# Latent attention: turning the first third of the probabilities in its own step, and giving the first two heads' maxima one by one

## The chip, the cores and the metric

The kernel runs on one core of a Trainium2 chip. The metric is the device time of the whole kernel in microseconds; the kernel holds four layers, and the change touches one stage of the first.

## The reference, cut to what matters

The stage computes causal attention for 32 sequences of 256 tokens, with 8 query heads that share 2 key heads of latent width 32.

```python
q = (x @ wq).reshape(Bq, Tq, N_KV, N_REP, HEAD_DIM)     # N_KV = 2, N_REP = 4
k_lat = (x @ wk_down).reshape(Bq, Tq, N_KV, D_LAT)      # D_LAT = 32
v_lat = (x @ wv_down).reshape(Bq, Tq, N_KV, D_LAT)
k = jnp.einsum('bkhl,ld->bkhd', k_lat, wk_up)
v = jnp.einsum('bkhl,ld->bkhd', v_lat, wv_up)
scores = jnp.einsum('bqhrd,bkhd->bhrqk', q, k) * scale
scores = jnp.where(causal, scores, jnp.finfo(scores.dtype).min)
probs = jax.nn.softmax(scores, axis=-1)
y = jnp.einsum('bhrqk,bkhd->bqhrd', probs, v)
return y.reshape(Bq, Tq, N_HEADS * HEAD_DIM) @ wo
```

## The kernel before

A step `g` is one key head of one sequence: four query heads, each with 128x128 scores for the first half of the queries and 128x256 for the second. `latent_attention` is called twice, with 32 steps each; two sequences (four steps) make a round. In a step TensorE computes the scores into four PSUM banks, VectorE takes the negated row maxima, ScalarE the exponentials with their row sums. The probabilities are then turned (transposed) on TensorE in three thirds of four blocks through two PSUM banks that alternate, copied to SBUF by ScalarE (the first third, `lead_sb`) and VectorE (the other two, `turned_sb`), and multiplied with the values (`pe_mix`). The software pipeline has turning one step and mixing two steps behind the scores; even slots also hold the spreading of the inverse sums and a query projection, odd slots the output, the value and a key projection. Each engine takes its work in the order of its program, and the scores of a step wait until all exponentials of the step before are done.

Of the kernel before, what the change touches and what calls it, by code (L numbers as in the profile page):

```python
# [23 lines left out]
ALU = mybir.AluOpType  # L24
ACT = mybir.ActivationFunctionType
AX = mybir.AxisListType

P = 128
B, T = 32, 256
# [329 lines left out]
def there(i, n, per, rounds):  # L359

    return not isinstance(i, int) or 0 <= i * per + n < rounds * per
# [181 lines left out]
def latent_attention(nc, ps, m, w, first_pair, pairs, move, weights):  # L543


    S = STEPS
    W = 3 * P
    with ExitStack() as mem:
# [5 lines left out]
        pr, nm, pt = buf("probs", P, 2, 4, W), buf("minus_max", P, 2, 2, 2, 2), buf("probs_t", P, 2, 4, W)  # L554
# [4 lines left out]
        def here(i, n, per):  # L559
            return there(i, n, per, pairs)  # L560

        def blocks(x, g, t):
            return x[:, g % 2].rearrange("p h w -> p (h w)")[:, 4 * t * P:4 * (t + 1) * P]

        def pe_scores(pe, i, g):

            u, c = g % 4 // 2, g % 2
            pe.wait_ge(*S["exps"].at(i, g - 1))
            if c == 0:
                pe.wait_ge(*S["k_sb"].at(i, g // 2))  # L570
                pe.wait_ge(*S["q_sb"].at(i, g // 2))
            for r in range(4):
                rows = slice(32 * r, 32 * r + 32)
                pe.matmul(ps[:, r, P:W], qt[rows, u, c, P:T], kt[rows, u, c, :], start=True, stop=False)
            for r in range(4):
                rows = slice(32 * r, 32 * r + 32)
                pe.matmul(ps[:, r, 0:P], qt[rows, u, c, 0:P], kt[rows, u, c, 0:P], start=False, stop=False)
            for s in range(2):
                for e in range(2):
                    rows = slice(64 * e, 64 * e + 64)  # L580
                    for h in range(2):
                        mm = pe.matmul(bank(ps, 2 * s + e, 3, P)[64 * h:64 * h + 64, ::2], one[rows, rows],  # L582
                                       hide[rows, h:h + 1].to_broadcast([64, 2, P]), start=False, stop=True)
                mm.then_inc(*S["scores"].inc)

        def pe_turn(pe, i, g, t):
            if t == 0 and not here(i, g + 1, 4):
                pe.wait_ge(*S["exps"].at(i, g))
            if t == 2:
                pe.wait_ge(*S["lead_sb"].at(i, g))  # L590
            else:
                pe.wait_ge(*S["turned_sb"].at(i, 2 * (g - 1) + t))
            for k in range(4):
                mm = pe.transpose(ps[:, 4 + (g + t) % 2, k * P:(k + 1) * P], blocks(pr, g, t)[:, k * P:(k + 1) * P],
                                  m["ident"][:])
            mm.then_inc(*S["turned"].inc)
# [29 lines left out]
        def pe_project(pe, i, n, w, name):  # L626
            for c in range(2):
                mm = pe.matmul(ps[:, 7, c * T:(c + 1) * T], w(c), xf[:, n % 2], start=True, stop=True)
            mm.then_inc(*S[name].inc)
# [7 lines left out]
        def pe_v(pe, i, n):  # L637
            for tb in range(2):
# [1 line left out]
                               start=True, stop=True)  # L640
            mm.then_inc(*S["v_ps"].inc)

        names = dict(copied=2, scores=8, rowmax=8, exps=4, turned=12, lead_sb=4, turned_sb=8, mixed=4, rowsum=2, widened=2, spread=2,
                     spread_sb=2, attended=2, q_ps=2, q_sb=2, k_ps=2, k_sb=2, v_ps=2, v_sb=2, o_ps=2, o_sb=2)
        with Stage(pairs, **names), Stage(1, moved0=TOK), nc.Block() as block:
            @block.tensor
            def _(pe):
                def slot(i, g):
                    u = g // 2
                    if here(i, g - 2, 4):  # L650
                        pe_mix(pe, i, g - 2)
                    if here(i, g, 4):
                        pe_scores(pe, i, g)
                    if here(i, g - 1, 4):
                        pe_turn(pe, i, g - 1, 0)
                    if g % 2 == 0 and here(i, u - 1, 2):
                        pe_spread(pe, i, u - 1)
                    if g % 2 == 1:
                        if here(i, u + 1, 2):
                            pe.wait_ge(*S["q_sb"].at(i, u + 1))  # L660
                        if here(i, u - 1, 2):
                            pe_out(pe, i, u - 1)
                        if here(i, u + 1, 2):
                            pe_v(pe, i, u + 1)
                    if here(i, g - 1, 4):
                        pe_turn(pe, i, g - 1, 1)
                        pe_turn(pe, i, g - 1, 2)
                    if g % 2 == 0 and here(i, u + 1, 2):
                        if here(i, u - 1, 2):
                            pe.wait_ge(*S["spread_sb"].at(i, u - 1))  # L670
                        else:
                            pe.wait_ge(*S["k_sb"].at(i, u + 1))
                        pe_project(pe, i, u + 1, lambda c: wq[:, c], "q_ps")
                    if g % 2 == 1 and here(i, u + 2, 2):
                        pe.wait_ge(*S["copied"].at(i, u + 2))
                        pe.wait_ge(*S["v_sb"].at(i, u + 1))
                        pe.wait_ge(*S["o_sb"].at(i, u - 1))
                        pe_project(pe, i, u + 2, lambda c: wk[:, c].rearrange("p r l -> p (r l)"), "k_ps")

                written_out(pairs, 1, 1, lambda i: [slot(i, g) for g in range(4)])  # L680

            @block.gpsimd
# [32 lines left out]
            @block.scalar  # L715
            def _(act):
                act.preload_act_table_set("exp_and_others")

                def exps(i, g):
                    u, c = g % 4 // 2, g % 2  # L720
                    act.wait_ge(*S["turned"].at(i, 3 * (g - 2) + 2))
                    if c == 0:
                        act.wait_ge(*S["rowsum"].at(i, g // 2 - 2))
                    for s in range(2):
                        act.wait_ge(*S["rowmax"].at(i, 2 * g + s))
                        for e in range(2):
                            for qb in range(2):
                                span = slice(qb * P, P + qb * T)
                                head = 4 * c + 2 * s + e
                                last = act.activation(pr[:, g % 2, 2 * s + e, span], ps[:, 2 * s + e, span], ACT.Exp,  # L730
                                                      bias=nm[:, g % 2, s, qb, e:e + 1],
                                                      accum_out=sums[:, u, qb, head:head + 1])
                    last.then_inc(*S["exps"].inc)

                def slot(i, g):
                    u = g // 2
                    if g % 2 == 0 and here(i, u + 1, 2):
                        act.wait_ge(*S["k_ps"].at(i, u + 1))
                        act.activation(kt[:, 1 - u], bank(ps, 7, 2, T), ACT.Copy).then_inc(*S["k_sb"].inc)
                    if g % 2 == 1 and here(i, u + 1, 2):  # L740
                        act.wait_ge(*S["q_ps"].at(i, u + 1))
                        act.activation(qt[:, 1 - u], bank(ps, 7, 2, T), ACT.Copy).then_inc(*S["q_sb"].inc)
                    if here(i, g - 1, 4):
                        act.wait_ge(*S["turned"].at(i, 3 * (g - 1)))
                        act.wait_ge(*S["mixed"].at(i, g - 3))
                        act.activation(blocks(pt, g - 1, 0), ps[:, 4 + (g - 1) % 2], ACT.Copy).then_inc(*S["lead_sb"].inc)
                    if here(i, g, 4):
                        exps(i, g)

                written_out(pairs, 1, 1, lambda i: [slot(i, g) for g in range(4)])  # L750

            @block.vector
            def _(dve):
                def rowmax(i, g, s):
                    dve.wait_ge(*S["scores"].at(i, 2 * g + s))
                    dve.wait_ge(*S["exps"].at(i, g - 2))
                    for qb in range(2):
                        last = dve.tensor_reduce(nm[:, g % 2, s, qb], ps[:, 2 * s:2 * s + 2, qb * P:P + qb * T], AX.X,  # L758
                                                 ALU.max, negate=True)
                    last.then_inc(*S["rowmax"].inc)  # L760

                def turned(i, g, t):
                    dve.wait_ge(*S["turned"].at(i, 3 * g + t))
# [4 lines left out]
                def slot(i, g):  # L768
                    u = g // 2
                    if g % 2 == 0 and here(i, u - 1, 2):  # L770
                        dve.wait_ge(*S["exps"].at(i, g - 1))
                        dve.wait_ge(*S["widened"].at(i, u - 2))
                        dve.reciprocal(rs[:], sums[:, 1 - u]).then_inc(*S["rowsum"].inc)
                    if g % 2 == 1 and here(i, u - 1, 2):
# [1944 lines left out]
```

## Time and profile before

| what | value |
|---|---|
| time, median of 3 | 2833.56 us (2832.0 to 2837.6) |
| profiled execution, its own time / span of its profile | 2835.26 us / 2833.5 us |
| exponentials of the stage (line 730), first and last start | 106.9 us to 647.0 us (another stage lies between the two calls) |
| granted TensorE clock, 107 to 300 us / 440 to 648 us | 0.99 / 0.95 |
| busy from 107 to 300 us: PE / DVE / ACT / POOL | 172.14 / 133.94 / 136.18 / 72.91 us of 193.00 |

PE is TensorE's matmuls, PEld its weight loads, DVE VectorE, ACT ScalarE, POOL GpSimd. In a line of the timeline the first number is the start in us from the beginning of the span, the second how long the group lasted, and the bracket gives how long the engine was idle before it and what ended that wait. An engine that waits in the timeline was released by the line named.

### The profile page before, as it was taken

The numbers are of one execution on the slowest core, as the hardware profiler recorded it, in microseconds if no ns is written. First come the engines' busy times: TensorE is split into PE (matmuls) and PEld (weight loads), VectorE is DVE, ScalarE is ACT, GpSimd is POOL, SyncE is SP. The second block draws the span as 40 slices with busy tenths as digits, with TensorE's granted clock in tenths as the row PEclk, the third lists the DMA queues.
The fourth block names the chain that finished last, engine by engine and source line by source line (L and its number), as shares of the span: only waits on it lengthen the run. The fifth ranks groups of instructions, "written<-read, shape, count | busy, mean of one in ns | idle before, by whom it ended". The sixth has DMA issues, their size and how long they took to land. (4 is left out here: it accounts for less than half of the span.)

```text
span 2833.5 us, 61506 instructions
## 1 busy us (share of the span) xinstructions
PE 2590.6 (91%) x21708; PEld 1733.8 (61%) x21708; DVE 2148.7 (76%) x3970; ACT 1946.9 (69%) x5552; POOL 1114.5 (39%) x1268
## 2 busy tenths in 40 slices
PE   6699898997889989779899999998999999999898
PEld 3476896764654434345567777776446777777643
DVE  4577564776776779767689999996448999999676
ACT  4477565776754544364389999997448999999744
POOL 0244343430004634330065556553216555555431
PEclk9799998997999999889999999999999999999999
DMA  4200120000000000030000000000000000000000
GB/s 150 79 24 24 53 72 28 24 25 8 9 17 1 1 0 1 23 72 1 29 2 2 2 2 2 2 2 21 1 9 2 2 2 2 2 2 2 2 26 34
DMA packets 83168, 53.89 MB, mean 19 GB/s; under 512 B 28848, under 2 KB 75568, under 8 KB 82864
## 3 DMA queue, kind: packets, MB, share of 16 engines
q1 hardware_dynamic: 78768, 41.56, 5.2%
q0 software_dynamic: 4096, 8.40, 1.0%
q8 instruction: 176, 2.88, 0.4%
q14 instruction: 128, 1.05, 0.1%
HBM read 31.59 MB, written 18.35 MB: 18 GB/s over the span
## 5 line engine op out<-in xcount | busy, mean ns | idle before, releaser
L2319 ACT ACTIVATE probs<-banks,minus_max,rnorm 128x128 f32<-128x128 f32 x1024 | 460.1, 469 | 4.3 <-DVE minus_max L2415 4.3
L2222 POOL TENSOR_TENSOR qk_cross<-qk_raw,rope_scaled 128x512 f32<-128x512 f32 x256 | 326.1, 1275 | 12.9 <-ACT qk_raw L2352 0.3
L2188 PE MATMUL banks<-weights,hf 128*128 128x512 f32 x512 | 278.0, 626 | 5.0 <-ACT kt L2348 5.0
L2232 POOL TENSOR_TENSOR qk_rot<-qk_rot,rnorm 128x512 f32<-128x512 f32 x128 | 133.5, 1043 | 285.7 <-DVE qk_rot L2448 285.3
L2319 ACT ACTIVATION_READ_ACCUMULATOR probs<-banks,minus_max,rnorm 128x1 f32 x1024 | 223.2, 218 | 0.0
L2395 DVE COPY probs_t<-banks 128x512 f32<-128x512 f32 x256 | 175.7, 686 | 46.0 <-PE banks L2154 45.4
L2154 PEld LDWEIGHTS banks<-ident,probs 128*128 128x128 f32 x1024 | 126.8, 140 | 136.7 <-issue 132.9
L730 ACT ACTIVATE probs<-banks,minus_max 128x128 f32<-128x128 f32 (+1 forms) x512 | 206.6, 438 | 5.2 <-DVE minus_max L758 5.0
L2441 DVE TENSOR_TENSOR qk_rot<-qk_raw,rope_scaled 128x512 f32<-128x512 f32 x256 | 175.2, 724 | 0.0
L2197 PE MATMUL banks<-ident,qk_rot 128*128 128x128 f32 x1024 | 159.7, 279 | 13.6 <-DVE qk_rot L2448 8.5
L758 DVE TENSOR_REDUCE minus_max<-banks 128x2 f32<-128x256 f32 (+1 forms) x256 | 124.8, 549 | 62.3 <-PE banks L582 62.3
L2429 DVE TENSOR_REDUCE sumsq<-qk_sq 128x16 f32<-128x1024 f32 x128 | 154.7, 1209 | 14.2 <-issue 7.1
L2448 DVE TENSOR_TENSOR qk_rot<-qk_rot,qk_cross 128x1024 f32<-128x1024 f32 x128 | 161.5, 1261 | 4.4
L2154 PE MATMUL banks<-ident,probs 128*128 128x128 f32 x1024 | 153.8, 273 | 8.3 <-DVE probs_t L2395 8.3
L2411 DVE TENSOR_REDUCE minus_raw<-banks 128x8 f32<-128x1024 f32 x128 | 155.3, 1213 | 3.5 <-PE banks L2145 3.4
L2634 DVE SCALAR_TENSOR_TENSOR qk_rot<-banks,b1t,qk_rot 128x512 f32<-128x512 f32 x96 | 71.8, 749 | 104.5 <-ACT qk_rot L2587 90.7
L2171 PE MATMUL banks<-v_tok,probs_t 128*64 128x64 f32 x3072 | 147.9, 225 | 0.0
L2197 PEld LDWEIGHTS banks<-ident,qk_rot 128*128 128x128 f32 x1024 | 114.8, 142 | 45.5 <-issue 32.9
L2182 PE MATMUL banks<-weights,hf 128*128 128x512 f32 x256 | 135.0, 610 | 5.2 <-POOL hf L335 5.2
L2171 PEld LDWEIGHTS banks<-v_tok,probs_t 128*64 128x64 f32 x3072 | 130.1, 138 | 11.9 <-issue 11.9
L2285 PE MATMUL banks<-ot,weights 128*128 128x128 f32 x1024 | 136.2, 276 | 0.0
L2333 ACT ACTIVATE qk_sq<-qk_raw 128x1024 f32<-128x1024 f32 x128 | 134.2, 1049 | 0.1
(368 smaller groups left out, 6929.9 us busy)
## 6 DMA issues: line engine op xcount, KB each, us to landing
sorted_x<-zero_rows SPq DMA_DIRECT2D x10, 512.0 KB, 6.6
rows_in<-sorted_x SPq DMA_DIRECT2D x18, 256.0 KB, 3.1
sorted_y<-rows_out SPq DMA_DIRECT2D x18, 256.0 KB, 2.4
x_res<-in_x SPq DMA_DIRECT2D x8, 512.0 KB, 6.4
out_x<-x_res SPq DMA_DIRECT2D x16, 256.0 KB, 2.0
w1b<-in_L_ffn_w SPq DMA_DIRECT2D x8, 256.0 KB, 4.0
s_branch<-in_L_ffn_w SPq DMA_DIRECT2D x8, 256.0 KB, 5.7
w1g<-in_L_ffn_W SPq DMA_DIRECT2D x8, 256.0 KB, 2.8
```

Of the source, the lines that this page charges most:

```text
L730: last = act.activation(pr[:, g % 2, 2 * s + e, span], ps[:, 2 * s + e, span], ACT.Exp, bias=nm[:, g % 2, s, qb, e:e + 1], accum_out=sums[ ...
L2154: mm = pe.transpose(ps[:, 4, n * P:(n + 1) * P], pr[:, k % 2, 4 * h + n], m["ident"][:])
L2171: mm = pe.matmul(ps[64 * w:64 * w + 64, 5, at], pt[:, h, n * P + 64 * w:n * P + 64 * w + 64], vm[:, at] if tb and not w else va[:, k % 4, ...
L2188: pe.matmul(ps[:, misc(k, j)], hf[:, n // 2 % 2, 0, n % 2 * P:(n % 2 + 1) * P], wqkv[:, w:w + QW], start=True, stop=True).then_inc(*S[name ...
L2197: mm = pe.transpose(ps[:, misc(k, j), c * P:(c + 1) * P], st[:, n % 4, first:first + P], m["ident"][:])
L2222: return pool.tensor_tensor(by_half(tw[:, n, at]), by_half(qk[:, n, at])[:, :, ::-1, :], tab[:, n, 2 * w + 1].rearrange("p (a d) -> p a d" ...
L2319: last = act.activation(pr[:, k % 2, head], ps[:, 2 * (k % 2) + par, c * P:(c + 1) * P], ACT.Exp, scale=rn[:, k % 4, head:head + 1], bias= ...
L2395: dve.tensor_copy(pt[:, h], ps[:, 4]).then_inc(*S["turned_sb"].inc)
L2411: dve.tensor_reduce(nr[:].rearrange("p (b c) -> p b c", b=2), ps[:, 2 * (k % 2):2 * (k % 2) + 2].rearrange("p b (c t) -> p b c t", c=4), A ...
L2429: dve.tensor_reduce(ss[:], by_head(sq[:]), AX.X, ALU.add).then_inc(*S["sumsq"].inc)
L2441: last = dve.tensor_tensor(by_head(st[:, n, at]), by_head(qk[:, n % 2, at]), tab[:, n % 2, 2 * w:2 * w + 1].to_broadcast([P, HEADS, DH]), ...
L2448: dve.tensor_tensor(st[:, n], st[:, n], tw[:, n % 2], ALU.add).then_inc(*S["rotated"].inc)
```

## The change

The program of TensorE now turns the first third of step `g` at the end of slot `g`, once the first two heads' exponentials are done, and not in slot `g + 1` behind the scores. `exps` is therefore counted twice a step, once for each two heads. `rowmax` is counted three times a step: head 0 alone, head 1 alone, heads 2 and 3 together; VectorE has six reductions over the same elements in place of four.

```diff
 def pe_scores(pe, i, g):
-    pe.wait_ge(*S["exps"].at(i, g - 1))
+    pe.wait_ge(*S["exps"].at(i, 2 * (g - 1) + 1))
 ...
 def pe_turn(pe, i, g, t):
-    if t == 0 and not here(i, g + 1, 4):
-        pe.wait_ge(*S["exps"].at(i, g))
+    if t == 0:
+        pe.wait_ge(*S["exps"].at(i, 2 * g))
+    if t == 1 and not here(i, g + 1, 4):
+        pe.wait_ge(*S["exps"].at(i, 2 * g + 1))
 ...
 # TensorE, slot(i, g)
     if here(i, g, 4):
         pe_scores(pe, i, g)
-    if here(i, g - 1, 4):
-        pe_turn(pe, i, g - 1, 0)
 ...
             pe_project(pe, i, u + 2, lambda c: wk[:, c].rearrange("p r l -> p (r l)"), "k_ps")
+    if here(i, g, 4):
+        pe_turn(pe, i, g, 0)
 ...
 # ScalarE, exps(i, g)
     for s in range(2):
-        act.wait_ge(*S["rowmax"].at(i, 2 * g + s))
         for e in range(2):
+            act.wait_ge(*S["rowmax"].at(i, 3 * g + (2 if s else e)))
 ...
-    last.then_inc(*S["exps"].inc)
+        last.then_inc(*S["exps"].inc)
 ...
 # VectorE
 def rowmax(i, g, s):
     dve.wait_ge(*S["scores"].at(i, 2 * g + s))
-    dve.wait_ge(*S["exps"].at(i, g - 2))
-    for qb in range(2):
-        last = dve.tensor_reduce(nm[:, g % 2, s, qb], ps[:, 2 * s:2 * s + 2, qb * P:P + qb * T], AX.X,
-                                 ALU.max, negate=True)
-    last.then_inc(*S["rowmax"].inc)
+    dve.wait_ge(*S["exps"].at(i, 2 * (g - 2) + 1))
+    for heads in (slice(0, 2),) if s else (slice(0, 1), slice(1, 2)):
+        for qb in range(2):
+            last = dve.tensor_reduce(nm[:, g % 2, s, qb, heads],
+                                     ps[:, 2 * s + heads.start:2 * s + heads.stop, qb * P:P + qb * T],
+                                     AX.X, ALU.max, negate=True)
+        last.then_inc(*S["rowmax"].inc)
```

## Rows read from the trace of the kernel before

**Rows 1.** Timeline, 180 to 188 us: an odd slot up to the next scores

```profile
182.61 1.95 DVE L758 TENSOR_REDUCE minus_max<-banks 128x2 f32<-128x256 f32 x4 [0.40 <-PE banks L582]
...
184.35 1.04 PE L594 MATMUL banks<-ident,probs 128*128 128x128 f32 x8
...
185.09 1.28 DVE L766 COPY probs_t<-banks 128x512 f32<-128x512 f32 x2
...
185.32 1.10 PE L628 MATMUL banks<-xf,wk_lat 128*128 128x256 f32 x4
...
186.47 0.86 PE L608 MATMUL banks<-probs_t,v_tok 128*32 128x256 f32 x16
...
187.26 0.31 PEld L574 LDWEIGHTS banks<-kt,qt 32*128 32x128 f32 x8 [0.20 <-ACT probs L730]
```

**Rows 2.** Timeline, 188 to 190 us: the first third's turn and copy, even slot

```profile
188.47 0.66 PE L594 MATMUL banks<-ident,probs 128*128 128x128 f32 x4
...
189.16 0.60 ACT L746 ACTIVATE probs_t<-banks 128x512 f32<-128x512 f32 x1 [1.56 <-PE banks L594]
```

More of the change, by code:

```diff
@@ L641, in pe_v @@
             mm.then_inc(*S["v_ps"].inc)
-        names = dict(copied=2, scores=8, rowmax=8, exps=4, turned=12, lead_sb=4, turned_sb=8, mixed=4, rowsum=2, widened=2, spread=2,
+        names = dict(copied=2, scores=8, rowmax=12, exps=8, turned=12, lead_sb=4, turned_sb=8, mixed=4, rowsum=2, widened=2, spread=2,
                      spread_sb=2, attended=2, q_ps=2, q_sb=2, k_ps=2, k_sb=2, v_ps=2, v_sb=2, o_ps=2, o_sb=2)
@@ L770, in slot @@
                     if g % 2 == 0 and here(i, u - 1, 2):
-                        dve.wait_ge(*S["exps"].at(i, g - 1))
+                        dve.wait_ge(*S["exps"].at(i, 2 * (g - 1) + 1))
                         dve.wait_ge(*S["widened"].at(i, u - 2))
```

## The prediction

> Where the change acts, 64 attention steps of one key head each run at a period of about 5.9 us, and two loops close almost together at the next step's scores. One runs through ScalarE: scores, row maxima, turned third, its copy, exponentials; the scores' weights wait last for the exponentials, 0.20 us [rows 1]. The other runs through VectorE and TensorE: scores, four reductions in 1.95 us, the small copies, the two turned copies in 1.28 us, the projection, the mix. The mix starts at 186.47, right behind the copies (186.37) and the projection (186.42), and the scores follow it 0.79 us later, at 187.26, without an idle gap on TensorE [rows 1].
>
> The change shortens the first loop. The lead copy, which now stands behind a 1.56 us wait for the turn [rows 2], can run while the scores are computed, and exponentials can begin after one head's maxima instead of two heads'. I estimate 0.5 us a step. But the second loop hardly lets that through and becomes longer. Six reductions replace four over the same elements; by the four in 1.95 us, two more starts add about 0.17 us. The turn of four blocks moves from behind the scores, where VectorE was the one to wait for, to the end of the slot, between projection and mix. Eight transposes take 1.04 us, four alone 0.66 us [rows 1, 2], so four more occupy TensorE about 0.4 us. In odd steps the projection ends within 0.05 us of the mix, so most of it lands on the loop; in even steps part of it hides behind the copies.
>
> Sum: 0.17 us plus about 0.1 to 0.4 us of turning, less about 0.1 us of wait for ScalarE at the scores, is 0.3 us a step; times 64 that is some 19 us.
>
> It would end faster if the scores truly wait for ScalarE alone and TensorE's overlap absorbs the turn: then 0.2 us a step comes back, and the time is about 2821 us.
>
> I predict 2852 us, range 2826 to 2874, with chances of 0.17 for faster by over 0.2%, 0.11 for within 0.2%, and 0.72 for slower by over 0.2%.

## The result and the profile after

The kernel became slower, as forecast. The interval is at 95%.

| | before | after |
|---|---|---|
| time, median | 2835.47 us (4 runs) | 2852.5 us (2851.09 to 2857.68, 4 runs) |
| ratio to before | | 1.0065 [1.0053, 1.0077] |
| span of the profile | 2833.5 us | 2849.6 us |
| a step in the steady part, from scores to scores (odd / even slot) | 5.87 / 5.90 us | 6.23 / 6.24 us |

The steps are read off the starts of the scores' matmuls (line 574) in the two timelines. From the first to the last scores of a call, the first call grew from 183.55 to 192.94 us and the second from 184.43 to 192.75 us, 17.7 us together. The two spans differ by 16.1 us, so everything outside these two stretches came out 1.6 us shorter in these two executions.

The timeline of the kernel after, an odd slot from its scores (184.07) to the next ones, answers to [rows 1]. The first column is the start, the second the length.

```profile
184.07 0.71 PE L574 MATMUL banks<-kt,qt 32*128 32x256 f32 x8
...
185.29 2.08 DVE L761 TENSOR_REDUCE minus_max<-banks 128x1 f32<-128x128 f32 x6 [0.39 <-PE banks L582]
...
186.64 1.04 PE L596 MATMUL banks<-ident,probs 128*128 128x128 f32 x8
...
187.82 1.27 DVE L770 COPY probs_t<-banks 128x512 f32<-128x512 f32 x2
...
188.04 1.10 PE L630 MATMUL banks<-xf,wk_lat 128*128 128x256 f32 x4 [0.36 <-DVE s_branch L798]
...
188.98 0.60 PE L596 MATMUL banks<-ident,probs 128*128 128x128 f32 x4
...
189.19 0.64 ACT L741 ACTIVATE kt<-banks 128x512 f32<-128x512 f32 x1
...
189.51 0.86 PE L610 MATMUL banks<-probs_t,v_tok 128*32 128x256 f32 x16
189.68 0.64 ACT L748 ACTIVATE probs_t<-banks 128x512 f32<-128x512 f32 x1
190.30 0.31 PEld L574 LDWEIGHTS banks<-kt,qt 32*128 32x128 f32 x8 [0.20 <-issue]
```

The copies end at 189.09, but the mix starts at 189.51: between projection and mix now stands the turn of four blocks (188.98). Before, the mix followed the copies' end by 0.10 us [rows 1]. So the turned copies no longer come last ahead of the mix: the projection waits for the small copy `s_branch` (L798), the turn follows the projection, and the mix follows the turn. The scores follow the mix by 0.79 us, as before.

An even slot of the kernel before, from its scores on, for comparison:

```profile
187.26 0.71 PE L574 MATMUL banks<-kt,qt 32*128 32x256 f32 x8
...
189.65 0.36 ACT L730 ACTIVATE probs<-banks,minus_max 128x128 f32<-128x128 f32 x1
...
190.94 1.28 DVE L766 COPY probs_t<-banks 128x512 f32<-128x512 f32 x2
...
191.08 1.13 PE L628 MATMUL banks<-xf,wq_lat 128*128 128x256 f32 x4 [0.62 <-DVE inv_spread L786]
...
192.37 0.86 PE L608 MATMUL banks<-probs_t,v_tok 128*32 128x256 f32 x16 [0.16 <-DVE probs_t L766]
```

The even slot of the kernel after. Its projection stands 0.13 us and its copies 0.14 us later against the scores (190.30) than they did before, and the mix 0.34 us later:

```profile
191.52 2.08 DVE L761 TENSOR_REDUCE minus_max<-banks 128x1 f32<-128x128 f32 x6 [1.89 <-PE banks L582]
...
192.26 0.37 ACT L732 ACTIVATE probs<-banks,minus_max 128x128 f32<-128x128 f32 x1 [1.94 <-DVE minus_max L761]
...
194.12 1.27 DVE L770 COPY probs_t<-banks 128x512 f32<-128x512 f32 x2
...
194.25 1.13 PE L630 MATMUL banks<-xf,wq_lat 128*128 128x256 f32 x4 [1.21 <-DVE inv_spread L790]
...
195.22 0.60 PE L596 MATMUL banks<-ident,probs 128*128 128x128 f32 x4
...
195.75 0.86 PE L610 MATMUL banks<-probs_t,v_tok 128*32 128x256 f32 x16
```

ScalarE did get what the change meant for it. The lead copy no longer waits for the turn [rows 2]; the first exponential starts 1.96 us behind the scores (192.26), against 2.39 us in the kernel before (189.65 behind 187.26). It turned that into a longer wait: 1.94 us for the maxima in this slot, where it had waited 1.56 us for the turn [rows 2], and 123.5 us in all on the page of the kernel after (after the bar: busy, mean ns, idle before and its releaser):

```profile
L732 ACT ACTIVATE probs<-banks,minus_max 128x128 f32<-128x128 f32 (+1 forms) x512 | 207.5, 431 | 123.5 <-DVE minus_max L761 123.5
```

### The profile page after: what moved, and what is told of

Same layout as the page of the kernel before. It is cut to its first block and busy times, and to the rows that moved or that the text cites. A ratio compares the mean times of both kernels' runs of the same rounds, so it can differ in the third digit from the quotient of the medians.

```text
span 2849.6 us, 61698 instructions
## 1 busy us (share of the span) xinstructions
PE 2581.8 (91%) x21708; PEld 1728.1 (61%) x21708; DVE 2156.2 (76%) x4098; ACT 1949.3 (68%) x5552; POOL 1116.3 (39%) x1268
## 5 line engine op out<-in xcount | busy, mean ns | idle before, releaser
L732 ACT ACTIVATE probs<-banks,minus_max 128x128 f32<-128x128 f32 (+1 forms) x512 | 207.5, 431 | 123.5 <-DVE minus_max L761 123.5
L761 DVE TENSOR_REDUCE minus_max<-banks 128x1 f32<-128x128 f32 (+3 forms) x384 | 133.0, 415 | 83.4 <-PE banks L582 83.4
```

## The experiments

Two theories stood against each other. Theory 1: the four transposes in their new place hold up the mix, and the two extra reductions add a little. The rival: the reductions are the cause. Two more runs ask whether ScalarE's loop ever set the step. All four ran on one chip beside the kernel before (2835.37 us there, median of 26 runs). The ratios given with their intervals differ by up to 0.06% from the quotients of the medians.

### The turn moved, the maxima as before

```diff
 # against the changed kernel
 ...
-act.wait_ge(*S["rowmax"].at(i, 3 * g + (2 if s else e)))
+act.wait_ge(*S["rowmax"].at(i, 2 * g + s))
 ...
-for heads in (slice(0, 2),) if s else (slice(0, 1), slice(1, 2)):
-    for qb in range(2):
-        last = dve.tensor_reduce(nm[:, g % 2, s, qb, heads],
-                                 ps[:, 2 * s + heads.start:2 * s + heads.stop, qb * P:P + qb * T],
-                                 AX.X, ALU.max, negate=True)
-    last.then_inc(*S["rowmax"].inc)
+for qb in range(2):
+    last = dve.tensor_reduce(nm[:, g % 2, s, qb], ps[:, 2 * s:2 * s + 2, qb * P:P + qb * T], AX.X,
+                             ALU.max, negate=True)
+last.then_inc(*S["rowmax"].inc)
```

> The turn of the first third stands at the end of its own step's slot, as in the change; the maxima are given as before, by four reductions. Theory 1 (the four transposes between projection and mix are the cause): in the trace after the change the mix starts 0.36 us later in an odd slot and 0.34 us later in an even one, counted from the scores, and the project's start accounts for 0.04 and 0.13 us of that. Without the two extra reductions those 0.04 and 0.13 us go and the turn's part stays: a step of about 6.15 us, some 5 us under the changed kernel, about 2847 us. Rival (the two extra reductions on VectorE are the cause): a step of 5.88 us and about 2835 us.

Measured: 2847.5 us (5 runs), ratio 1.0042 [1.0028, 1.0056]; a step 6.10 us in odd and 6.11 us in even slots, 0.05 us under the 6.15 us expected. Its timeline, an odd slot from the scores at 183.09:

```profile
184.31 1.95 DVE L760 TENSOR_REDUCE minus_max<-banks 128x2 f32<-128x256 f32 x4 [0.39 <-PE banks L582]
...
185.27 0.55 PE L641 MATMUL banks<-wvd,xf 128*128 128x64 f32 x4
...
186.18 0.28 DVE L791 COPY v_tok<-banks 128x128 f32<-128x128 f32 x1
...
186.71 1.28 DVE L768 COPY probs_t<-banks 128x512 f32<-128x512 f32 x2
...
186.94 1.10 PE L630 MATMUL banks<-xf,wk_lat 128*128 128x256 f32 x4 [0.23 <-DVE s_branch L796]
...
187.88 0.60 PE L596 MATMUL banks<-ident,probs 128*128 128x128 f32 x4
...
188.41 0.86 PE L610 MATMUL banks<-probs_t,v_tok 128*32 128x256 f32 x16
...
189.19 0.31 PEld L574 LDWEIGHTS banks<-kt,qt 32*128 32x128 f32 x8 [0.20 <-issue]
```

The mix starts 0.42 us behind the copies' end (187.99) with the reductions back at 1.95 us. The turn alone costs 0.23 us in an odd and 0.21 us in an even slot. The rival, by which the reductions were the whole cause and this kernel would take 2835 us, falls.

### The maxima split, the turn as before

```diff
 # against the kernel before
 ...
-act.wait_ge(*S["rowmax"].at(i, 2 * g + s))
 for e in range(2):
+    act.wait_ge(*S["rowmax"].at(i, 3 * g + (2 if s else e)))
 ...
-for qb in range(2):
-    last = dve.tensor_reduce(nm[:, g % 2, s, qb], ps[:, 2 * s:2 * s + 2, qb * P:P + qb * T], AX.X,
-                             ALU.max, negate=True)
-last.then_inc(*S["rowmax"].inc)
+for heads in (slice(0, 2),) if s else (slice(0, 1), slice(1, 2)):
+    for qb in range(2):
+        last = dve.tensor_reduce(nm[:, g % 2, s, qb, heads],
+                                 ps[:, 2 * s + heads.start:2 * s + heads.stop, qb * P:P + qb * T],
+                                 AX.X, ALU.max, negate=True)
+    last.then_inc(*S["rowmax"].inc)
```

> The maxima of the first two heads are given one by one, by six reductions, as in the change; the turn stays where it was, behind the next step's scores. Theory 1: only the 0.04 and 0.13 us by which VectorE's later work is put off reach the mix, so a step is about 5.97 us and the kernel takes about 2841 us. Rival (the reductions are the cause): about 6.2 us a step and 2852 us.

Measured: 2840.95 us (10 runs), ratio 1.0014 [1.0004, 1.0024]; a step 5.91 us in odd and 6.02 us in even slots, 0.04 and 0.12 us over the kernel before; the forecast of theory 1, about 5.97 us and 2841 us, was met. The reductions are a cause of their own, and the smaller one. An odd slot, from its scores:

```profile
182.81 0.71 PE L574 MATMUL banks<-kt,qt 32*128 32x256 f32 x8
...
184.03 2.08 DVE L759 TENSOR_REDUCE minus_max<-banks 128x1 f32<-128x128 f32 x6 [0.40 <-PE banks L582]
...
185.20 0.36 ACT L730 ACTIVATE probs<-banks,minus_max 128x128 f32<-128x128 f32 x1
...
185.37 0.55 PE L639 MATMUL banks<-wvd,xf 128*128 128x64 f32 x4
...
186.02 0.28 DVE L791 COPY v_tok<-banks 128x128 f32<-128x128 f32 x1
```

ScalarE's exponentials start 2.39 us behind the scores (185.20), as in the kernel before: with the turn in its old place, the split maxima do not let ScalarE begin earlier.

### The changed kernel with one block turned of four

```diff
 # against the changed kernel, pe_turn
-for k in range(4):
+for k in range(4 if t or 4 * i + g == 0 else 1):
```

> The changed kernel, in which the first third's turn makes one transpose of the four (all four only in the first step of each call), so three quarters of those probabilities are not renewed; every wait and every other instruction stays. Theory 1: the mix is released by VectorE's copies again, 0.10 to 0.15 us behind them, so a step is about 5.9 us (odd) and 6.0 us (even), some 17 us under the changed kernel, about 2836 us; though ScalarE then begins its exponentials 0.43 us earlier than in the kernel before, that gives nothing. Rival (reductions, or the new waits themselves): unchanged at about 2852 us. A third theory, in which ScalarE's loop set the step before and its relief can be used once TensorE is free, gives under 5.88 us a step and under 2833 us.

Measured: 2839.93 us (10 runs), ratio to the kernel before 1.0013 [1.0003, 1.0022]; a step 5.91 and 6.03 us. In its timeline, an odd slot, the mix (185.80) stands 0.10 us behind the copies' end (185.70) again:

```profile
184.42 1.28 DVE L770 COPY probs_t<-banks 128x512 f32<-128x512 f32 x2
...
185.58 0.27 PE L596 MATMUL banks<-ident,probs 128*128 128x128 f32 x1
...
185.80 0.86 PE L610 MATMUL banks<-probs_t,v_tok 128*32 128x256 f32 x16
```

With three of the four transposes gone, the step is that of the kernel with the maxima split alone, and 12.6 us of the loss are back. I had expected 2836 us; it came out 4 us higher. The expected steps of 5.9 and 6.0 us were met within 0.03 us. They are 0.065 us over the kernel before on average, which times 64 is some 4 us, so 2836 us did not follow from them. The kernel is not faster than the one before: ScalarE's earlier start bought nothing even with only one transpose ahead of the mix.

### The kernel before with ScalarE's work shortened

```diff
 # against the kernel before
-accum_out=sums[:, u, qb, head:head + 1])
+accum_out=None if s else sums[:, u, qb, head:head + 1])
 ...
-dve.reciprocal(rs[:], sums[:, 1 - u]).then_inc(*S["rowsum"].inc)
+for qb in range(2):
+    last = dve.reciprocal(rs[:, qb].rearrange("p (c s e) -> p c s e", c=2, s=2),
+                          sums[:, 1 - u, qb].rearrange("p (c s e) -> p c s e", c=2, s=2)[:, :, 0:1]
+                          .to_broadcast([P, 2, 2, 2]))
+last.then_inc(*S["rowsum"].inc)
```

> The kernel before, in which the exponentials of the third and fourth head of a step leave out their row sums (the inverses of the first two heads' sums are used for them). This shortens ScalarE's work alone, by an estimated 0.3 to 0.4 us a step. If the step of the kernel before is set by VectorE's reductions and copies, the projection and the mix, and not by the exponentials, the step stays at 5.88 us and the time at 2835 us within 0.2%. If the exponentials set it, as the release of the scores' weight loads in the profile says, a step loses up to 0.3 us and the kernel up to 20 us.

Measured: 2836.55 us (10 runs), ratio 0.9999 [0.9989, 1.0008]; a step 5.86 and 5.90 us. The timeline of its odd slot, from the scores at 180.13:

```profile
184.11 1.38 ACT L730 ACTIVATE probs<-banks,minus_max 128x128 f32<-128x128 f32 x4
185.17 0.62 PEld L608 LDWEIGHTS banks<-probs_t,v_tok 128*32 128x32 f32 x16 [0.42 <-issue]
...
185.32 0.65 ACT L739 ACTIVATE kt<-banks 128x512 f32<-128x512 f32 x1
...
185.99 0.31 PEld L574 LDWEIGHTS banks<-kt,qt 32*128 32x128 f32 x8 [0.20 <-issue]
```

In the kernel before, the same slot and the same copy of the keys:

```profile
181.39 0.71 PE L574 MATMUL banks<-kt,qt 32*128 32x256 f32 x8
...
186.95 0.65 ACT L739 ACTIVATE kt<-banks 128x512 f32<-128x512 f32 x1
```

ScalarE has its exponentials behind it 0.37 us earlier (its copy of the keys starts 5.19 us behind the scores and not 5.56 us), and the next scores come no sooner. The 0.20 us before the weight loads is still there; only the releaser's name is gone.

## Why the prediction was right on the time, and where its terms were off

The main cause of the slowdown is shown: the turn of four blocks, which used to run behind the scores while VectorE worked on the maxima, now runs between the projection and the mix, in the chain of VectorE and TensorE that sets the step. With the turn moved and the maxima left as they were, the kernel took 2847.5 us against 2835.37 us, a step 6.10 us in place of 5.88. With three of its four transposes left out, the changed kernel fell from 2852.5 to 2839.9 us. The two extra reductions are the rest: with the maxima split and the turn left where it was, the kernel took 2840.95 us.

**The chain that sets the step.** The prediction named scores, reductions, small copies, turned copies, projection, mix, with the mix close behind copies and projection. That held for the kernel before. In the changed kernel the scores still follow the mix by 0.79 us, and what moved the mix against the scores moved the step by as much. But the turned copies are no longer last ahead of the mix there: they end 0.42 us before it in an odd slot, and the chain runs from the small copies through the projection and the turn to the mix.

**ScalarE's loop closing almost together with it.** The prediction read the wait of the scores' weight loads, 0.20 us and put down to the exponentials, as a wait for ScalarE, and took 0.1 us a step back for it. This step failed: nothing came back. In the kernel before, with the row sums of two of a step's four heads left out, ScalarE was done 0.37 us earlier, and the kernel took the same time (ratio 0.9999 [0.9989, 1.0008]); the same 0.20 us stood there without ScalarE as releaser. It stands in the changed kernel too, where ScalarE has gone on to its copy of the keys (189.19) 1.11 us before the scores (190.30). So the engine that the profile names as releaser was merely the last one to signal; TensorE, which takes its work in order, was not ready sooner. For the same reason the change's own gain, exponentials that begin 0.43 us earlier (the prediction said 0.5), was worth nothing.

**Two more reductions, 0.17 us a step.** The prediction names the 1.95 us of the four reductions as the source of the 0.17 us, but that number alone does not give it. VectorE needed 2.08 us for six where four took 1.95: 0.13 us for both. Beside the moved turn a step pays all of it (6.10 to 6.23 us). With the turn in its old place it paid 0.12 us in even slots and 0.04 us in odd ones. The traces suggest why. In an odd slot of the kernel before, VectorE's next copy, that of the values, starts only at the end of the reductions (184.56), right after TensorE's value matmuls (184.51):

```profile
183.96 0.55 PE L639 MATMUL banks<-wvd,xf 128*128 128x64 f32 x4
...
184.55 0.29 DVE L789 COPY v_tok<-banks 128x128 f32<-128x128 f32 x1
```

With the maxima split alone it starts 0.09 us before the reductions end (186.02 against 186.11). With the turn moved and four reductions, where the value matmuls are done long before (185.82), it starts 0.08 us before their end (186.18 against 186.26). That fits a wait of some 0.08 us for the matmuls in the kernel before, into which part of the longer reductions fell. No run changed that wait alone.

The Trainium skill, "Perfetto Trace Analysis", section "Optimizing Scalar/DVE Operations", gives about 125 ns of overhead for each VectorE instruction on PSUM, which would be an estimated 0.25 us for the two. The trace shows 0.13 us, and the measurement decides. The same section says that breaking up instructions of an engine that is not saturated may let work be completed sooner where it causes bubbles on others. The trace bears this out for ScalarE's start, 0.43 us earlier, but only together with the moved turn (with the maxima split alone the exponentials start 2.39 us behind the scores, as before); and the split instructions lay on the chain that sets the step, while ScalarE's wait did not.

**The turn, 0.1 to 0.4 us a step.** Measured: 0.23 us in odd slots and 0.21 us in even ones, by the kernel with the turn moved and the maxima left as they were. That lies in the forecast range, but odd and even slots, for which the prediction expected most and only part of 0.4 us, came out alike. In the odd slot the mix moved from 0.10 to 0.42 us behind the copies' end, but the copies ended 0.08 us earlier against the scores (4.90 us behind them and not 4.98), with the old turn gone from behind the scores. In the even slot the copies ended where they had, and the mix moved from 0.15 to 0.36 us behind their end.

**The sum.** The prediction had 0.3 us a step, times 64, 19 us. A steady step grew by 0.35 us: 0.13 us for the reductions, 0.22 us for the turn, and nothing back from ScalarE. Times 62 intervals that would be 21.7 us. The stretches from first to last scores grew by 17.7 us only. Of the 4 us between, 3.3 lie in the first two intervals of each call: at 0.35 us each these four would have grown by 1.4 us, and they became 1.9 us shorter (24.6 us in all, 26.5 before). The rest is spread over single steps; neither was traced further. So it is partly luck that the predicted 2852 us lies so close to the 2852.5 us measured. The step was 0.05 us too short, the ramps had been left out, and the 2833.56 us on which the forecast was built lie 1.9 us under the 2835.47 us beside which the change was measured: 19 us of slowdown were forecast and 17.0 us came.

## What to carry to other kernels

Before work is moved to an "earlier" slot, see what stands behind it in the same engine's order: taking four transposes away from behind the scores brought the turned copies 0.08 us forward in odd slots and not at all in even ones, and ahead of the mix the same four cost 0.2 us a step on balance. A wait that names one engine by 0.2 us is no proof that this engine sets the step when another arrives almost together; compare the distance to the preceding work of the waiting engine (here 0.78 to 0.79 us from mix to scores in every kernel), or shorten the named engine's work alone and see whether the step moves. Splitting an instruction to release a consumer sooner paid nothing here, as the consumer was not on the chain and the split instructions were.

## What the runs showed of the hardware that was not expected

A further reduction in VectorE's queue cost 0.065 us (0.13 us for two more over the same elements), though even the shortest one lasts 286 ns by itself. The rows of the kernel after show single lengths; the six of a step add up to 2.49 us, and the group lasts 2.08 us, so that each overlaps the one before it by some 0.08 us:

```profile
L761 DVE TENSOR_REDUCE minus_max<-banks 128x1 f32<-128x256 f32 x128 | 52.9, 413 | 0.0
...
L761 DVE TENSOR_REDUCE minus_max<-banks 128x2 f32<-128x512 f32 x64 | 43.4, 678 | 0.0
...
L761 DVE TENSOR_REDUCE minus_max<-banks 128x1 f32<-128x128 f32 x128 | 36.6, 286 | 83.4 <-PE banks L582 83.4
...
L761 DVE TENSOR_REDUCE minus_max<-banks 128x2 f32<-128x256 f32 x64 | 26.4, 412 | 0.0
```

Likewise one transpose alone takes 0.27 us, four 0.60 us and eight 1.04 us, so that a further one in a row cost about 0.11 us in these groups.
